# Mixture of experts: a mask product that shuts out foreign tokens, and expert outputs summed in PSUM

### What does this kernel compute?

```python
E = Wr.shape[1]                       # 8
x = inputs.reshape(B * T, D)          # 2048 x 128
C = N // E                            # 256 places in each expert
probs = jax.nn.softmax(x @ Wr + br, axis=-1)
gate = jnp.max(probs, axis=-1, keepdims=True)
idx = jnp.argmax(probs, axis=-1)
mask = jax.nn.one_hot(idx, E)
pos = (jnp.cumsum(mask, axis=0) * mask).astype(jnp.int32)
mask = mask * (pos < C)
...
expert_in = jnp.einsum('nd,nec->ecd', x, dispatch)      # dispatch = combine
h = jax.nn.relu(jnp.einsum('ecd,edf->ecf', expert_in, W1) + b1[:, None, :])
eo = jnp.einsum('ecf,efd->ecd', h, W2) + b2[:, None, :]
out = jnp.einsum('ecd,nec->nd', eo, combine)
...
x = _layernorm(x + out)
```

### Which lines change?

Each group gets a table `routes`, which holds 1 for the expert that a token was given to. It is turned on TensorE, and VectorE makes `shut` of it: 0 for a token's own expert, -3e38 for the others. A fourth product in each step of `hidden` adds that row to all 128 hidden units, so that the relu gives 0 for foreign tokens. `output` is now one fp32 product with W2 stationary and the hidden rows moving in 512 columns; the eight experts of a group are summed in one PSUM bank. ScalarE copies the sum to SBUF, TensorE turns it back in four transposes, and VectorE adds it once for each block, scaled by the gate. Some calls stand at other steps, `values[0]` lies in the space of `wo` and is cleared later, and two constant tables are written by VectorE at the start of the last part.

```diff
@@ tensor_program
-            pe.matmul(at, w1_hi[:, w], gxt_lo[g % 2][:, :], start=False, stop=True).then_inc(hid_psum, 1)
+            pe.matmul(at, w1_hi[:, w], gxt_lo[g % 2][:, :], start=False, stop=False)
+            if x == 0:
+                pe.wait_ge(shut_ready, g + 1)
+            pe.matmul(at, expert_row[:, x, :], shut[g % 2][:, :], start=False, stop=True).then_inc(hid_psum, 1)
+
+        def turn_routes(g):
+
+            pe.wait_ge(routes_ready, g + 1)
+            pe.wait_ge(weight_t_ready, g + 1)
+            for j in range(GB):
+                m = pe.matmul(routed_bank[g % 2][:, j * P:(j + 1) * P], routes[g][:, j, :], ident_b[:, :], start=True, stop=True)
+            m.then_inc(routes_psum, 1)

         def output(step):

+            g, x = step // E1, step % E1
             pe.wait_ge(hid_ready, step + 1)
-            if step >= 2:
-                pe.wait_ge(expert_read, step - 1)
+            if x == 0 and g >= 2:
+                pe.wait_ge(combined, g - 1)
+            pe.matmul(output_bank[g % 2], w2s[:, x, :], hid[step % 2][:, :], start=(x == 0),
+                      stop=(x == E1 - 1)).then_inc(expert_psum, 1)
+
+        def turn_sums(g):
+
+            pe.wait_ge(summed_ready, g + 1)
             for j in range(GB):
-                m = pe.matmul(output_bank[step % 2][:, j * P:(j + 1) * P], hid[step % 2][:, j * P:(j + 1) * P],
-                              w2s[:, step % E1, :], start=True, stop=True)
-            m.then_inc(expert_psum, 1)
+                m = pe.transpose(output_bank[g % 2][:, j * P:(j + 1) * P], summed[g % 2][:, j * P:(j + 1) * P], ident)
+            m.then_inc(turned_psum, 1)
...
         pe.wait_ge(acc_read[1], QUADS)
+        turn_weight(0)
+        pe.wait_ge(rows_set, 2)
+        turn_routes(0)
         hidden(0)
-        turn_weight(0)
         bias(0)
...
+            if x == 1 and g >= 1:
+                turn_sums(g - 1)
+            if x == 4 and g + 1 < GROUPS:
+                turn_weight(g + 1)
             if x == 5 and g + 1 < GROUPS:
-                turn_weight(g + 1)
+                turn_routes(g + 1)
...
+        turn_sums(GROUPS - 1)
@@ scalar_program
+        def summed_rows(g):
+
+            act.wait_ge(expert_psum, (g + 1) * E1)
+            nc.scalar.activation(summed[g % 2][:, :], output_bank[g % 2], ACT.Copy).then_inc(summed_ready, 1)
...
+            if x == 0 and g >= 1:
+                summed_rows(g - 1)
...
+        summed_rows(GROUPS - 1)
         norm_root(nc, act, norm4, GROUPS - 1, eps[:, :])
@@ vector_program
+        def shut_experts(g):
+
+            dve.wait_ge(routes_psum, g + 1)
+            if g >= 2:
+                dve.wait_ge(hid_psum, (g - 1) * E1)
+            nc.vector.tensor_scalar(shut[g % 2][0:32, :], routed_bank[g % 2], SHUT, -SHUT, ALU.mult, ALU.add).then_inc(shut_ready, 1)
+
+        def combine(g):
+
+            dve.wait_ge(y_ready, g + 1)
+            dve.wait_ge(turned_psum, g + 1)
             for j in range(GB):
                 n = g * GB + j
-                m = nc.vector.scalar_tensor_tensor(y[:, n, :], output_bank[step % 2][:, j * P:(j + 1) * P],
-                                                   weight[g][:, j * E1 + x:j * E1 + x + 1], y[:, n, :], ALU.mult, ALU.add)
-            m.then_inc(expert_read, 1)
+                m = nc.vector.scalar_tensor_tensor(y[:, n, :], output_bank[g % 2][:, j * P:(j + 1) * P], gate[g][:, j:j + 1],
+                                                   y[:, n, :], ALU.mult, ALU.add)
+            m.then_inc(combined, 1)
...
         dve.wait_ge(setup_done, 1)
+        nc.vector.tensor_copy(expert_row[:, :, :], ident[:, 0:E1].unsqueeze(2).broadcast_to([P, E1, P])).then_inc(rows_set, 1)
+        nc.vector.tensor_copy(ident_b[:, :], ident).then_inc(rows_set, 1)
         choose(0)
...
         statistics3(2)
         statistics3(3)
+        shut_experts(0)
         begin(0)
         apply3(2)
         for step in range(GROUPS * E1):
             g, x = step // E1, step % E1
-            combine(step)
+            dve.wait_ge(hid_psum, step + 1)
...
+            if x == 2 and g >= 1:
+                combine(g - 1)
+                statistics4(g - 1)
...
-            if x == 1 and g >= 1:
-                statistics4(g - 1)
-            if x == 7 and g >= 1:
+            if x == 6 and g + 1 < GROUPS:
+                shut_experts(g + 1)
+            if x == 6 and g >= 1:
                 apply4(g - 1)
...
+        combine(GROUPS - 1)
         statistics4(GROUPS - 1)
         apply4(GROUPS - 1)
```

More of the change, by code:

```diff
@@ L560, in mix_and_sigmoid_attention @@
         k_stack = [sb(f"k{n}", [STACK, QUAD, T], BF16) for n in range(2)]
-        values = [sb(f"v{n}", [P, NB, QUAD, 32]) for n in range(2)]
+        values = [wo.rearrange("p n (j d) -> p n j d", j=QUAD), sb("v1", [P, NB, QUAD, 32])]
         x_loaded = sem("x_loaded")
@@ L692, in _ @@
             pool.wait_ge(zeroed, 4)
+            pool.wait_ge(out_ready, GROUPS)
             for n in range(2):
@@ L1103 @@
 CAPACITY = B * T // E1
+SHUT = 3e38
 PAD = 96
@@ L1148, in mixture_of_experts @@
     weight_bank = [x[0:PAD, 0:P] for x in small_bank]
+    routed_bank = [x[0:32, :] for x in small_bank]
     def blocks(x):
@@ L1165, in mixture_of_experts @@
     ones = sb("ones", [P, P], BF16)
+    ident_b = experts["w1"][:, E1 * P // 2:E1 * P // 2 + P // 2].bitcast(BF16)
     eps = sb("eps", [P, 1])
@@ L1182, in mixture_of_experts @@
     top = two("top", [P, GB])
-    gate = two("gate", [P, GB])
+    gate = [sb(f"gate{g}", [P, GB]) for g in range(GROUPS)]
     chosen = [sb(f"chosen{g}", [P, GB, E1], BF16) for g in range(GROUPS)]
@@ L1187, in mixture_of_experts @@
     placed = two("placed", [P, GB, E1])
+    routes = [sb(f"routes{g}", [P, GB, 32], BF16) for g in range(GROUPS)]
+    shut = two("shut", [P, HALF], BF16)
+    expert_row = experts["w1"][:, 0:E1 * P // 2].bitcast(BF16).rearrange("p (e u) -> p e u", e=E1)
     weight = [sb(f"weight{n}", [P, PAD]) for n in range(GROUPS)]
@@ L1191, in mixture_of_experts @@
     hid = [in_z_t() for _ in range(2)]
+    summed = [in_z_t() for _ in range(2)]
     final = in_z_t(N * P).rearrange("p (n d) -> p n d", d=P)
@@ L1217, in mixture_of_experts @@
     hid_ready = sem("hid_ready")
+    routes_ready = sem("routes_ready")
+    routes_psum = sem("routes_psum")
+    shut_ready = sem("shut_ready")
+    rows_set = sem("rows_set")
     expert_psum = sem("expert_psum")
-    expert_read = sem("expert_read")
+    summed_ready = sem("summed_ready")
+    turned_psum = sem("turned_psum")
+    combined = sem("combined")
     final_ready = sem("final_ready")
@@ L1236, in gpsimd_program @@
             nc.gpsimd.memset(weight[g][:, :], 0.0)
+            nc.gpsimd.memset(routes[g][:, :, :], 0.0)
+        for n in range(2):
+            nc.gpsimd.memset(shut[n][:, :], 0.0)
         nc.gpsimd.tensor_copy(upto[:, :], consts_f[:, 2 * P:3 * P]).then_inc(setup_done, 1)
@@ L1399, in scalar_program @@
                 high_part(g + 1)
-            if x == 5 and g + 1 < GROUPS:
+            if x == 4 and g + 1 < GROUPS:
                 turned_weight(g + 1)
+            if x == 0 and g >= 1:
+                summed_rows(g - 1)
             for n, at in ((2, 2), (3, 9)):
@@ L1447, in scale @@
             dve.wait_ge(exp_ready, g + 1)
-            nc.vector.tensor_reduce(gate[p][:, :], ex[p][:, :, :], AX.X, ALU.add).then_inc(routed[g], 1)
+            nc.vector.tensor_reduce(gate[g][:, :], ex[p][:, :, :], AX.X, ALU.add).then_inc(routed[g], 1)
             dve.wait_ge(routed[g], 6)
-            nc.vector.reciprocal(gate[p][:, :], gate[p][:, :]).then_inc(routed[g], 1)
+            nc.vector.reciprocal(gate[g][:, :], gate[g][:, :]).then_inc(routed[g], 1)
             dve.wait_ge(routed[g], 7)
@@ L1453, in scale @@
                 dve.wait_ge(gxt_psum, g - 1)
-            nc.vector.tensor_tensor(gx[p][:, :, :], x3[:, rows(g), :], gate[p][:, :].unsqueeze(2).broadcast_to([P, GB, P]),
+            nc.vector.tensor_tensor(gx[p][:, :, :], x3[:, rows(g), :], gate[g][:, :].unsqueeze(2).broadcast_to([P, GB, P]),
                                     ALU.mult).then_inc(gx_ready, 1)
@@ L1480, in weigh @@
             dve.wait_ge(routed[g], 9)
+            nc.vector.tensor_copy(routes[g][:, :, 0:E1], placed[p][:, :, :]).then_inc(routes_ready, 1)
             nc.vector.tensor_tensor(weight[g][:, 0:GB * E1].rearrange("p (j e) -> p j e", j=GB), placed[p][:, :, :],
-                                    wide(gate[p]), ALU.mult).then_inc(weight_ready, 1)
+                                    wide(gate[g]), ALU.mult).then_inc(weight_ready, 1)
         def low_part(g):
@@ L1492, in begin @@
             nc.vector.tensor_tensor(y[:, rows(g), :], blocks(turned_bank[g % 2]), x3[:, rows(g), :], ALU.add).then_inc(y_ready, 1)
[L1494 to L1501, removed]
+        def shut_experts(g):
[6 more added lines that the diff above has]
+            dve.wait_ge(turned_psum, g + 1)
             for j in range(GB):
                 n = g * GB + j
```

(8 more changed lines are left out.)

### What did one profiled run look like?

One profiled execution on the slowest core, in us unless ns is written; L12 is line 12 of the kernel. 1 busy time (PEld: TensorE's weight loads), 2 busy tenths in 40 slices (PEclk: granted clock), 3 DMA queues, 4 the chain that ended last, 5 costly groups with the idle time before them and its releaser, 6 DMA issues. The chain is left out here.

```text
span 681.5 us, 12717 instructions
## 1 busy us (share of the span) xinstructions
PE 612.0 (90%) x4267; PEld 345.4 (51%) x4267; DVE 466.3 (68%) x1554; ACT 478.8 (70%) x885; POOL 74.9 (11%) x156
## 2 busy tenths in 40 slices
PE   5799999999999999999888953979999998869995
PEld 4466556665566665555458842212222222238884
DVE  3666776667777677777545787336675666987887
ACT  4687787777877877877652564959889888634542
POOL 0011111111111111111137003000000000000000
PEclk9899999999999999999898977979999999959998
DMA  5000000000000000000011026852345441000000
GB/s 189 1 2 1 1 0 2 1 1 1 1 1 1 1 1 1 2 1 1 1 57 33 1 83 132 132 100 44 59 60 59 63 55 21 1 0 1 1 32 31
DMA packets 13580, 20.11 MB, mean 30 GB/s; under 512 B 2632, under 2 KB 7784, under 8 KB 13400
## 3 DMA queue, kind: packets, MB, share of 16 engines
q1 hardware_dynamic: 13096, 18.85, 14.3%
q0 software_dynamic: 432, 0.59, 0.6%
HBM read 15.24 MB, written 4.19 MB: 29 GB/s over the span
## 5 line engine op out<-in xcount | busy, mean ns | idle before, releaser
L297 ACT ACTIVATE a_e<-a_e,a_min 128x1024 f32<-128x1024 f32 (+7 forms) x256 | 195.3, 765 | 38.2 <-DVE a_min L355 37.2
L355 DVE CUSTOM_DVE_ANT_0 a_e<-psum,a_masks 128x1024 f32<-128x1024 f32 (+7 forms) x256 | 179.9, 754 | 41.8 <-PE psum L208 41.7
L887 ACT ACTIVATE z_t<-psum 128x896 f32<-128x896 f32 (+4 forms) x192 | 140.6, 823 | 26.3 <-PE psum L782 25.4
L223 PE MATMUL psum<-a_e,a_vs 128*64 128x512 f32 (+3 forms) x768 | 143.6, 501 | 5.4 <-POOL a_vs L420 4.5
L1020 DVE TENSOR_TENSOR z_t<-z_t,e_consts 128x128 f32<-128x128 f32 x256 | 67.9, 287 | 60.6 <-ACT z_t L887 57.2
L782 PE MATMUL psum<-m_q,m_k 96*128 96x512 bf16 (+3 forms) x384 | 85.4, 338 | 16.5 <-DMA m_k<-k_parts 10.9
L223 PEld LDWEIGHTS psum<-a_e,a_vs 128*64 128x64 f32 x768 | 47.6, 136 | 81.6 <-issue 43.7
L420 POOL TENSOR_TENSOR a_vs<-a_v,a_rec 128x128 f32<-128x128 f32 x128 | 52.2, 408 | 299.3 <-DVE a_rec L363 209.0
L797 PE MATMUL psum<-z_t,m_v 128*32 128x512 f32 (+3 forms) x768 | 82.9, 506 | 2.0 <-DVE z_t L1020 2.0
L208 PE MATMUL psum<-a_qh,a_kh 64*128 64x384 f32 (+3 forms) x384 | 74.2, 381 | 4.2 <-DVE a_min L355 4.2
L782 PEld LDWEIGHTS psum<-m_q,m_k 96*128 96x128 bf16 x384 | 27.3, 98 | 98.7 <-ACT z_t L887 68.8
(11 more groups left out here) (155 smaller groups left out, 763.2 us busy)
## 6 DMA issues: line engine op xcount, KB each, us to landing
m_q<-q_parts SPq DMA_DIRECT2D x72, 64.0 KB
m_k<-k_parts SPq DMA_DIRECT2D x63, 64.0 KB
q_parts<-m_part SPq DMA_DIRECT2D x12, 128.0 KB, 2.3
k_parts<-m_signed SPq DMA_DIRECT2D x12, 128.0 KB, 2.1
z_t<-in_x_t SPq DMA_DIRECT2D x2, 512.0 KB, 5.0
m_work<-in_x_rows SPq DMA_DIRECT2D x1, 1024.0 KB, 4.8
z_t<-in_w SPq DMA_DIRECT2D x2, 512.0 KB
out<-z_t SPq DMA_DIRECT2D x4, 256.0 KB, 2.5
```

The lines of the kernel that those rows point to most:

```text
L223: m = pe.matmul(z_acc[h * DH0:(h + 1) * DH0, c0:c1], v_scaled[i][:, h, :], e[h][i][:, c0:c1], start=(PLACE[i] == 0), stop=True, skip_group ...
L297: nc.scalar.activation(e[h][i][:, :], e[h][i][:, :], ACT.Exp, bias=row_min[:, h, i:i + 1], scale=-1.0, accum_out=row_sum[:, h, i:i + 1]).t ...
L355: nc.vector.tensor_tensor_reduce(e[h][i][:, :], scored(s, what, i, h), masks[:, T - w:T], 1.0, LARGEST, ALU.add, ALU.min, row_min[:, h, i: ...
L887: nc.scalar.activation(a[j][k % RING1][:, c0:c1], tiles[at % SLOTS][:, c0:c1], ACT.Sigmoid, scale=4.0 * DH1 ** -0.5).then_inc(attn_ready, 1)
```

### How long did it take before?

| what | value |
|---|---|
| device time, median of 3 runs | 685.5 us (683.78 to 685.99) |
| the profiled execution's own time | 683.32 us |
| its span | 681.5 us |
| granted TensorE clock, mean of the span | 0.957 of full speed |
| TensorE matmul busy, whole span | 612.0 us (90%) |
| VectorE busy, whole span | 466.3 us (68%) |
| ScalarE busy, whole span | 478.8 us (70%) |
| GpSimd busy, whole span | 74.9 us (11%) |
| VectorE accumulations of `combine` (L1504), 128 of them | 35.9 us busy |
| products of `output` (L1312), 256 records | 36.0 us busy |

### What was expected?

TensorE was taken to bound the 32 steps, with VectorE's accumulations mostly off the path. The terms 7.5 - 1 + 1.4 + 0.7 + 2 - 1 - 0.5, about 9 us, gave 694.5 us, between 690.5 and 697.5.

### Did it help?

Slower: a run takes 1.0% more time than it did.

The changed kernel took 691.28 us (median of 4 runs, 689.82 to 694.26) against 684.65 us (median of 4 runs, 683.78 to 685.99) for the kernel before, run beside it. The ratio is 1.0101 with a 95% interval of 1.0057 to 1.0145: slower by 1.0%. (Ratios here leave out runs that lie over 1.5% above the fastest of their kernel, among them eight of the 23 runs of the kernel before that stand beside the first three experiments, so they need not equal the ratio of two medians.) The profiled executions took 689.93 us and 683.32 us, with spans of 688.1 us and 681.5 us.

What follows compares the result with a forecast made beforehand.

Steps and rivals of the forecast that it cites:

- The mask product: In each of the 32 steps, TensorE's added product of 512 columns costs 0.235 us, 7.5 us in all.
- W2 as the stationary operand: In `output`, as many fp32 columns stream as before, 0.86 us against 0.89, saving 0.03 us a step, 1 us in all.
- The turned sums: Turning the sums back costs about 0.48 us a group, 1.4 us for the three groups inside the steps.
- The turned routes: Turning the routes on TensorE adds about 0.7 us.
- TensorE's remaining stalls: TensorE's few remaining stalls may give back 0.5 us.
- The tail: Behind the last product, a copy, four transposes and one accumulation replace two accumulations and a late normalization, saving about 1 us.
- The entry: At the start VectorE is on the path: table ahead of routing 1.3 us, mask making nearly 0.7 us more, 2 us.
- The strongest way that the prediction named to the other side: VectorE's backlog paces group changes and tail, mask product under half its neighbours' cost: near 683 us; unlikely, faster given 0.04.

Runs made afterwards that it cites:

- the first three experiments: Changed kernel without mask product, 684.77 us; changed kernel with bias ahead of first mask product, 690.59 us; kernel before with the change's value buffers, 680.17 us.

### Why was the prediction right?

The main cause of the slowdown is the mask product on TensorE. TensorE was already the engine that paced the 32 steps, and the change gives every step one more product of 512 columns, 0.23 us. With that product left out of the changed kernel, the 30 steps between the end of the second `output` and the end of the last fell from 63.44 to 57.18 us, by 6.26 of the 8.16 us by which they had grown over the kernel before (55.28 us). The same product added alone to the kernel before lengthened this stretch by 5.51 us and the kernel by a ratio of 1.0081 (1.0044 to 1.0118). What the change takes away, 112 accumulations on VectorE, was off the path: VectorE's busy time in the stretch fell from 48.17 to 22.84 us, and without the mask product the stretch was still 1.90 us longer than before.

The prediction was 694.5 us, a sum of seven terms that came to 9 us, in a range of 690.5 to 697.5 us; 691.28 us were measured, 6.6 us above the kernel before by the medians (ratio 1.0101, 1.0057 to 1.0145). Term by term:

- The mask product, put at 7.5 us for 32 steps (0.235 us each). The chain of waits shows 0.23 us each. Of the 32, 29 lie in the stretch of the 30 steps, 29 x 0.233 = 6.8 us, and taking them out gave back 6.26 us. The size per product was right; without it TensorE waited about 0.5 us more for hidden rows from ScalarE.
- W2 as the stationary operand, put at -1 us. `output` fell from 0.89 to 0.86 us a step, 0.9 us in 30 steps. Its weight loads (all of TensorE's in the stretch fell from 45.85 to 32.91 us) had been overlapped by products, so their leaving is worth no more than that.
- The turned sums, put at 1.4 us for three groups: 0.44 us each, 1.3 us. The turned routes, put at 0.7 us: 0.33 us each, and 0.2 us more for the first `hidden` product behind each, 1.6 us.
- TensorE's remaining stalls, put at -0.5 us: its idle time in the stretch fell from 1.41 to 0.89 us, about as forecast.
- The tail, put at -1 us: from the last product to the end it is 8.54 us where it was 9.43 us, -0.89 us.
- The entry, put at 2 us (an estimated 1.3 us for a table of 1024 columns and nearly 0.7 us for making the mask): 1.91 us in the pair of traces, and that agreement is luck. Up to the start of the first `output`, with TensorE's clock at 1.2 GHz (granted clock 0.50) from the routing of group 0 on in both, the entry grew by 3.97 us, from 15.49 to 19.46 us behind the last transposition of the attention. The tables cost less than forecast (0.74 us for two of them) and the mask pass took 0.65 us as said. What the prediction did not have is the order of work on TensorE: the turned weights and routes of group 0 now stand ahead of the first `hidden`, which starts 3.80 to 3.82 us later in all the traces taken (the tables' 0.74 us among them). The wait for the mask, about 1.1 us, is also longer than the mask pass, since VectorE first finishes statistics of two later groups; with the bias product issued ahead of that wait the first `output` came 1.34 us earlier. From the first `output` to the end of the second the changed kernel was then 2.06 us shorter (3.95 against 6.01 us), because the clock rose about 1 us behind the start of the first `output` in its execution and nearly 6 us behind it in the other. In the kernel before with only its value buffers moved, whose entry is the same code, the whole entry took 18.83 instead of 21.50 us; against that execution the change cost 4.58 us there.

From the last transposition of the attention to the end the pair of traces shows +9.18 us, against a sum of about 9 us; the closeness owes 2 us to the moment of the clock's rise, as said. That the medians differ by only 6.6 us, and the spans too, goes with the stretch ahead of it, which was 2.58 us shorter in the profiled execution of the changed kernel. This is not shown to belong to the change: three kernels with the same changed code up to there reached that transposition at 592.71, 592.75 and 597.83 us, and the main part of the change that acts there, the value buffers and their later clearing, gave a ratio of 1.0006 (0.9973 to 1.0040) when put alone into the kernel before. What the change costs is thus known to the interval of the ratio, about 4 to 10 us, and not better.

The strongest way that the prediction named to the other side, that VectorE's backlog set the pace and the mask product was cheap, is ruled out: left out of the changed kernel the product gives back 6.26 us, added alone to the kernel before it costs 5.51 us, and the accumulations paid nothing back. The 1.90 us that remain in the 30 steps without the mask product are 1.3 + 1.6 - 0.9 = 2.0 us by the terms on TensorE's products; how the changed stalls share in the difference was not taken apart. Not tested is the order of the first `hidden` and the turned routes, or of the mask and the statistics on VectorE; that they cost what the entry lost is read from the traces.

### What carries over to other kernels?

Before work is moved from one engine to another, read from the stage which engine's products follow one another without a gap in the chain of waits: there, 25 us taken off VectorE were worth nothing, and 0.23 us a step laid on TensorE were paid in nearly full. A new operand that a second engine must make is best consumed behind whatever the queue holds that does not need it; one product put ahead of the wait brought the first `output` 1.34 us forward in a pair of traces, though the kernel's times did not resolve it. A sum that comes out right can still have a wrong term: where the clock rises inside a stretch, compare the part ahead of the rise by itself. And where whole-kernel times scatter by more than the effect, compare the stretches between moments that all traces share: the stretch of 30 steps, all at full clock, came back to the last digit in a second execution, 55.28 us with the old steps and 63.44 us with the new ones.

### What did the runs show of the hardware?

TensorE's clock makes the same code take different times. In the windows view, the kernel before and that kernel with the value buffers moved (whose code from the transposition on is the same) read, 15 to 17.5 us behind the transposition (stretch, length, PE busy and records, granted clock, DMA share, GB/s):

```profile
610.29:612.79 2.50, 2.01 (x12) 0.50 0.00 0
```

```profile
610.01:612.51 2.50, 2.03 (x19) 1.00 0.00 0
```

One runs at 1.2 GHz (0.50) while the other is already back at 2.4 GHz (1.00). TensorE had done the same in both: it was busy for 2.35 and 2.37 of 5 us during the routing, and then for 4.32 and 4.30 of the next 5 us. The first `output` started 15.49 and 15.47 us behind the transposition and took 2.08 us in the one and 1.16 us in the other; the whole entry was 2.67 us longer in the one. The Trainium skill (TensorE: Matmul & The Clock Gate, "What's actually happening") says that the moment of the rise varies between runs of one kernel; this pair, two kernels with the same code there, agrees, with 21.50 against 18.83 us.

A copy from fp32 to bf16 with one source in SBUF ran at twice the pace that I had taken from a pass with two sources: 1024 columns in 0.69 us against 512 columns in 0.69 us. The Trainium skill (VectorE: DVE Perf Modes, "What auto-detection actually checks") describes a faster mode for an operation with a single source and its destination in SBUF, which a `tensor_tensor` cannot reach; these two rows agree with it.

`tensor_scalar` passes of VectorE took longer while GpSimd cleared a buffer; a `tensor_tensor` and the statistics beside a clearing did not. In the kernel before, the timelines of GpSimd and VectorE show

```profile
361.41 3.66 POOL L690 MEMSET m_q<- 32x4096 bf16 x1
365.02 3.53 POOL L691 MEMSET m_k<- 32x4096 bf16 x1
368.61 1.85 POOL L694 MEMSET m_v<- 128x1024 f32 x2
```

```profile
362.06 3.05 DVE L902 TENSOR_SCALAR m_cols<-m_cols 128x2 f32<-128x2 f32 x1
365.14 0.16 DVE L904 TENSOR_TENSOR m_cols<-m_cols,m_work 128x2 f32<-128x2 f32 x1
...
366.14 0.87 DVE L446 BATCH_NORM_STATS2 m_norm_stats<-m_work 128x6 f32<-128x128 f32 x4
```

A `tensor_scalar` over two columns took 3.05 us and ended with the first clearing. The `tensor_tensor` of the same width behind it took 0.16 us and the statistics 0.87 us, though both ran beside the next clearing; the statistics took 0.87 us without one too, in the kernel with its value buffers moved. The normalization, four `tensor_scalar` passes, took 1.77 us beside the clearing of the value buffers, and 1.11 us in that other kernel, where this clearing comes later. The Trainium skill (SBUF — State Buffer, "SBUF: two separate sides") describes a port pair that VectorE and GpSimd share as an exclusive lock, held for a whole instruction; the 3.05 us agree with it.
